# A decoder of six attentions and two feed-forward blocks in f32: a layer norm's scale and shift moved from the weights to the eviction of the transposed input, keys and values on lanes of their own, and a new order of work

## What was changed

It has four parts. (1) The `fold` and `folded` beats are gone. ScalarE evicts each `xT` in two halves of 128x128, each with scale = g and bias = b as per-partition operands. The weights stay as loaded; `k_bias` is made once per stage when its first keys come. (2) A transposed copy of x is loaded straight into `x_t` for A0, which has no `xT` beat any more; x itself is still loaded for the residual, and the loads of both are spread otherwise over the queues. (3) Each input has two lanes on TensorE, VectorE and ScalarE, one for the chain and one for keys and values, so that `K` and `V` can stand anywhere (symbols 0 to f for the chains, g to v for the keys, G to V for the pair masks). (4) All orders and places are written anew. TensorE's list has 1,584 beats.

```diff
-FOLDED = {"A1": ("Q",), "A2": ("Q",), "A3": ("Q",), "A4": ("Q",), "A5": ("Q", "K", "V"), "F0": ("H",), "F1": ("H",)}
-FOLD_IN = {"A0": ("A1",), "A1": ("F0", "A2"), "F0": (), "A2": ("A3",), "A3": ("A4",), "A4": ("A5",), "A5": ("F1",),
-           "F1": ()}
-def tensor_lane(x):
+def chain_of_tensor(x):
     for s in STAGES:
-        if x == 0:
-            yield from (("fold", t) for t in FOLD_IN[s])
-        yield "xT", s
+        if s != "A0":
+            yield "xT", s
         if s in FFN:
             yield from (("H", s, 0), ("H", s, 1), ("Y", s, 0), ("Y", s, 1))
             continue
...
+        yield from (("Q", s), ("S", s), ("mT", s), ("ST", s), ("shift", s))
         yield from (("PV", s, j) for j in range(GROUPS))
         yield from (("oT", s), ("nT", s), ("O", s))
+def keys_of_tensor(x):
+    for s in ATTN:
+        yield from (("K", s), ("V", s))
...
 TENSOR = """
-12435112212124110021100430022203111122220001100003403041212050201010210345204142411101444411554215415541521555000400
...
+gh21i12k0h101124i0111100221gi13gj002202203402il12502j0l1h54321h014452k01110441144112554h1gk203300ik14h15530353030502
...
+TENSOR_ORDER = in_turn(TENSOR, chain_of_tensor, keys_of_tensor)
...
+        def load_x_t(queue, x):
+            queue.dma_start(x_t[x][:], dram["x_t"][x:x + 1].rearrange("a (c p) n -> p (a c) n", p=128)
+                            ).then_inc(x_t_loaded[x], 16)
...
-                for x in FIRST[::2]:
-                    load_x(sp, x)
+                for x in FIRST:
+                    load_x_t(sp, x)
                 load_keys(sp)
                 load_stage(sp, "A1")
-                for x in FIRST[::2]:
-                    load_ctx(sp, x)
+                for x in FIRST:
+                    load_x(sp, x)
...
+                    elif kind == "load_x_t":
+                        sp.wait_ge(done["H"], nth(x - SETS, "H", "F1", 1))
+                        load_x_t(sp, x)
...
-                def shift_products(dst, s):
...
-                    if kind == "fold":
-                        shift_products(dst, s).then_inc(done["fold"], 1)
-                    elif kind == "xT":
-                        if s == "A0":
-                            pe.wait_ge(x_loaded[x], 16 * (x // SETS + 1))
-                        else:
-                            pe.wait_ge(done["x_hat"], nth(x, "x_hat", INPUT_LN[s]))
+                    if kind == "xT":
+                        pe.wait_ge(done["x_hat"], nth(x, "x_hat", INPUT_LN[s]))
                         transposes32(dst, x_hat[x], KC).then_inc(done["xT"], 1)
...
                 half = 2 * KC * D
                 act.dma_start(weights["A0"][:, 0:half], dram["weights_A0"][:, 0:half]).then_inc(first_loaded, 16)
-                for x in FIRST[1::2]:
-                    load_x(act, x)
                 act.dma_start(weights["A0"][:, half:], dram["weights_A0"][:, half:]).then_inc(stage_loaded["A0"], 16)
-                for x in FIRST[1::2]:
+                for x in FIRST:
                     load_ctx(act, x)
                 for x, kind, s, *part in SCALAR_ORDER:
                     if kind == "x_t":
-                        if s == "A0" and x >= SETS:
-                            act.wait_ge(done["H"], nth(x - SETS, "H", "F1", 1))
                         act.wait_ge(done["xT"], nth(x, "xT", s))
-                        nc.scalar.copy(x_t[x][:], bank((x, "xT", s))[:, 0:D].rearrange("p (c q) -> p c q", c=KC)
-                                       ).then_inc(done["x_t"], 1)
+                        act.wait_ge(stage_loaded[s], all_loaded(s))
+                        g, b = (column(s, LN[INPUT_LN[s]][k]) for k in ("g", "b"))
+                        for c in range(KC):
+                            ins = nc.scalar.activation(x_t[x][:, c, :], bank((x, "xT", s))[:, 128 * c:128 * c + 128], ACT.Identity,
+                                                       bias=b[:, c:c + 1], scale=g[:, c:c + 1])
+                        ins.then_inc(done["x_t"], 1)
...
-                        if s in FOLDED:
-                            act.wait_ge(bias_folded, STAGES.index(s))
+                        if s in biased:
                             for c in range(KC):
                                 ins = nc.scalar.activation(q_t[x][:, c, :], src[:, c, :], ACT.Identity,
-                                                           bias=q_bias[s][:, c:c + 1])
+                                                           bias=b_q[s][:, c:c + 1])
...
-                def fold_norm(x, s):
...
+                    if s not in biases_parted:
+                        part_biases(s)
...
                     if s == "A0":
+                        dve.wait_ge(x_loaded[x], 16 * (x // SETS + 1))
```

More of the change, by code:

```diff
@@ L159, in vector_lane, with keys_of_vector, masks_of_vector, chain_of_scalar @@
             yield "x_hat", n
-def scalar_lane(x):
+def keys_of_vector(x):
+    for s in ATTN:
+        if ATTN[s]["b"]:
+            yield from (("k_eo", s), ("v", s))
+def masks_of_vector(x):
+    yield "pairs", "in"
+def chain_of_scalar(x):
     for s in STAGES:
-        yield "x_t", s
+        if s != "A0":
+            yield "x_t", s
         if s in FFN:
             yield from (("h_t", s, 0), ("h_t", s, 1))
[L167 to L182, removed]
-        yield from (("square", n) for n in LNS_AFTER[s] if n in SQUARED)
-def pool_lane(x):
+        else:
+            yield "q_t", s
+            yield "m_t", s
+            yield from (("exp", s, j) for j in range(GROUPS))
+            yield "o_raw", s
+            yield "o_t", s
+        yield from (("square", n) for n in LNS_AFTER[s] if n in SQUARED)
+def keys_of_scalar(x):
+    for s in ATTN:
+        if not ATTN[s]["b"]:
+            yield from (("k_eo", s), ("v", s))
+def chain_of_pool(x):
     for s in STAGES:
@@ L275 @@
-310626461452734774747343343
-"""
-def in_turn(turns, lane):
-    left = [iter(list(lane(x))) for x in range(B)]
-    return [(x, *next(left[x])) for x in (int(digit, 16) for digit in "".join(turns.split()))]
-TENSOR_ORDER, VECTOR_ORDER, SCALAR_ORDER, POOL_ORDER, SYNC_ORDER = (
-    in_turn(t, lane) for t, lane in ((TENSOR, tensor_lane), (VECTOR, vector_lane), (SCALAR, scalar_lane),
-                                     (POOL, pool_lane), (SYNC, sync_lane)))
+01234567012345670156230741563207431652074106572310465723106301576203451762304230541726305471263450172653041276530142
@@ new lines, in in_turn @@
+def in_turn(turns, *lanes):
+    left = [iter(list(lane(x))) for lane in lanes for x in range(B)]
+    return [(n % B, *next(left[n])) for n in (SYMBOLS.index(symbol) for symbol in "".join(turns.split()))]
+TENSOR_ORDER = in_turn(TENSOR, chain_of_tensor, keys_of_tensor)
+VECTOR_ORDER = in_turn(VECTOR, chain_of_vector, keys_of_vector, masks_of_vector)
+SCALAR_ORDER = in_turn(SCALAR, chain_of_scalar, keys_of_scalar)
+POOL_ORDER = in_turn(POOL, chain_of_pool)
+SYNC_ORDER = in_turn(SYNC, loads_of_sync, pairs_of_sync, weight_of_sync)
@@ L443, in program @@
         x_loaded = sems("x_loaded")
+        x_t_loaded = sems("x_t_loaded")
         ctx_loaded = sems("ctx_loaded")
@@ L638, in _ @@
                 joined = [n for n in POST_NORM if residual_bias(FED_BY[n])]
+                joins = sorted(joined, key=lambda n: min(NTH[(y, "root", n)] for y in range(B)))
                 def join_shift(n):
@@ L646, in join_shift, with first_root @@
                                             ALU.add).then_inc(shifts_joined, 1)
+                def first_root(n):
+                    return min(nth(y, "root", n) for y in range(B))
                 def var_root(x, n):
@@ L1251 @@
     arrays["x"] = np.asarray(inputs["x"])
+    arrays["x_t"] = np.asarray(inputs["x"]).transpose(0, 2, 1)
     arrays["ctx_t"] = np.asarray(inputs["ctx_1024"]).transpose(0, 2, 1)
```

236 lines of the change are left out of this document (89 added, 147 removed).

## The computation

```
A0  self-attention, causal mask and a key mask, no biases      -> norm LN0
A1  attention to the context, key mask, no biases              -> norm LN1
F0  feed-forward 256 -> 1024 -> 256 with relu                  -> norm LN2
A2  attention to the context, mask per query and key, biases   -> norm LN3
A3  attention to the context, scores times a given 16x128x128 tensor,
    a mask of the same shape, biases                           -> norms LN4, LN5
A4  attention to the context, no mask, biases                  -> norm LN6
A5  self-attention, mask per query and key, biases             -> norm LN7
F1  feed-forward 256 -> 1024 -> 256 with gelu                  -> output
norm(x)      = (x - mean) / std * g + b          (g, b: 256 values each)
attention(x) = softmax(q k^T / 4 + mask) v w_o   (16 heads of 16 features)
```

## Baseline

| what | value |
|---|---|
| device time, median of 3 runs | 1144.33 us (1143.73 to 1145.36) |
| the profiled execution, first to last instruction (span) | 1145.2 us |
| the profiled execution's own time | not listed apart from its span; the three runs lie between 1.5 us below and 0.2 us above the span |
| TensorE, matmuls | 1111.5 us busy, 15,540 instructions |
| TensorE, weight loads | 939.9 us busy |
| VectorE | 685.4 us busy |
| ScalarE | 625.0 us busy |
| GpSimd | 210.3 us busy |

### Profiler output for the unedited kernel

One profiled execution on the slowest core, in us unless ns is written; L12 is line 12 of the kernel. 1 busy time (PEld: TensorE's weight loads), 2 busy tenths in 40 slices (PEclk: granted clock), 3 DMA queues, 4 the chain that ended last, 5 costly groups with the idle time before them and its releaser, 6 DMA issues.

```text
span 1145.2 us, 38130 instructions
## 1 busy us (share of the span) xinstructions
PE 1111.5 (97%) x15540; PEld 939.9 (82%) x15540; DVE 685.4 (60%) x1919; ACT 625.0 (55%) x1586; POOL 210.3 (18%) x319
## 2 busy tenths in 40 slices
PE   8899999999999999999999999999999999999998
PEld 6788888887878888888888888778888888877787
DVE  3364657689886445444667747864545556777651
ACT  3546544435446665645555655456655555655554
POOL 0021323121221011211222113111111221211200
PEclk9989999999999999999999999999999999999999
DMA  8610001111112000100111210111010001110000
GB/s 297 244 47 24 17 9 47 51 48 48 54 41 76 16 16 16 36 8 21 30 53 57 71 48 1 48 45 48 7 30 7 21 29 53 52 48 7 3 7 15
DMA packets 35914, 51.40 MB, mean 45 GB/s; under 512 B 5024, under 2 KB 29728, under 8 KB 32800
## 3 DMA queue, kind: packets, MB, share of 16 engines
q1 hardware_dynamic: 34208, 47.12, 12.1%
q10 hardware_dynamic: 1536, 1.84, 0.5%
HBM read 46.84 MB, written 2.10 MB: 43 GB/s over the span
## 4 chain that ended last, share of the span: by engine, by line
PE 80%; DVE 8%; issue 7%; POOL 2%; ACT 2%; DMA 1%; SPq 0%; ACTq 0%; POOLq 0%; DVEq 0%
PE bank L716 23%; PE bank L709 21%; PE bank L816 8%; PE bank L702 7%; PE bank L753 6%; PE bank L793 6%; PE bank L769 2%; DVE neg_max L1088 2%; PE bank L780 2%; PE bank L804 2%; POOL root L653 1%; PE bank L829 1%; PE bank L742 1%; DVE weight L1208 1%; DVE weight L1202 1%
## 5 line engine op out<-in xcount | busy, mean ns | idle before, releaser
L1088 DVE TENSOR_REDUCE neg_max<-bank 128x4 f32<-128x512 f32 x320 | 202.4, 683 | 66.2 <-PE bank L753 66.1
L653 POOL TENSOR_TENSOR root<-var_eps,halves 128x1 f32<-128x1 f32 x128 | 75.5, 591 | 754.8 <-DVE var_eps L1143 715.9
L982 ACT ACTIVATE exps_t<-bank 128x512 f32<-128x512 f32 x256 | 136.3, 605 | 27.4 <-PE bank L804 26.9
L716 PE MATMUL bank<-x_t,weights_A 128*128 128x128 f32 x1024 | 139.3, 286 | 1.6 <-ACT x_t L941 1.3
L716 PEld LDWEIGHTS bank<-x_t,weights_A 128*128 128x128 f32 x1024 | 128.1, 199 | 9.4 <-ACT x_t L941 2.8
L716 PE MATMUL bank<-x_t,weights_F 128*128 128x128 f32 x1024 | 124.7, 277 | 0.3
L716 PEld LDWEIGHTS bank<-x_t,weights_F 128*128 128x128 f32 x1024 | 119.5, 192 | 5.1 <-DVE neg_max L1088 2.2
L709 PE MATMUL bank<-weights_F,exps_t 128*128 128x256 f32 x512 | 121.1, 382 | 0.0
L816 PE MATMUL bank<-exps_t,v_one 128*32 128x128 f32 x3072 | 109.4, 278 | 4.0 <-issue 2.7
L753 PE MATMUL bank<-k_eo,q_t 32*128 32x256 f32 x1536 | 105.3, 389 | 0.3 <-issue 0.3
L709 PEld LDWEIGHTS bank<-weights_F,exps_t 128*128 128x128 f32 x512 | 93.4, 190 | 12.7 <-issue 1.2
(11 more groups left out here) (113 smaller groups left out, 1730.7 us busy)
## 6 DMA issues: line engine op xcount, KB each, us to landing
weight<-in_fside SPq DMA_DIRECT2D x16, 1024.0 KB, 4.9
weights_A<-in_weights_A SPq DMA_DIRECT2D x4, 1028.0 KB, 10.3
weights_F<-in_weights_F SPq DMA_DIRECT2D x2, 2054.0 KB, 14.8
pair_raw<-in_ik SPq DMA_DIRECT2D x64, 64.0 KB, 2.0
pair_raw<-in_ik_t SPq DMA_DIRECT2D x64, 64.0 KB, 2.0
drop_raw<-in_drop SPq DMA_DIRECT2D x16, 256.0 KB, 5.2
out<-x_sum SPq DMA_DIRECT2D x16, 128.0 KB, 1.7
x_hat<-in_x SPq DMA_DIRECT2D x13, 128.0 KB, 2.1
```

The costliest lines, as they stand in the source:

```text
L653: nc.gpsimd.tensor_tensor(root[x][:], var_eps[x][:], halves[:, e:e + 1], ALU.pow).then_inc(done["root"], 1)
L716: mm = nc.tensor.matmul(dst[:, 128 * f:128 * f + 128], w[:, c, 128 * f:128 * f + 128], tokens_t[:, c, :], start=(c == 0), stop=(c == KC - 1))
L982: nc.scalar.activation(dst, score_bank(x, "ST", s, j)[:], ACT.Exp, scale=DH ** -0.5).then_inc(done["exp"], 1)
L1088: nc.vector.tensor_reduce(neg_max[x][:, j, :], heads, AX_X, ALU.max, negate=True).then_inc(done["max"], 1)
```

## Forecast, written ahead of the run

TensorE was taken as the bound, busy 1111.5 of 1145.2 us. Gains of 13.4 + 8.9 + 3.4 + 2.2 + 27.1 + 16.5 = 71.5 gave 1073.7, stated as 1074 us; range 1060 to 1103.

## Timing with the edit

Change in run time: -4.2%.

The changed kernel takes 1096.4 us in the median of 4 runs (1094.8 to 1097.9), the kernel before 1144.0 beside it: a ratio of 0.9583, interval 0.9568 to 0.9597. It is faster by 4.2%, inside the range, and 22 us above the 1074 of the likeliest case.

What follows compares the result with a forecast made beforehand.

Steps and rivals of the forecast that it cites:

- case A: Whole kernel: the gains come as summed, 1074 us likeliest, 1060 to 1087; chance 0.70.
- B: Waits on TensorE stay, through VectorE's crowding in A3 or longer evictions: 1089, up to 1103 us; chance 0.17.
- C: Grouping TensorE's beats by shape saves nothing: 1101 us, up to 1118 with some waits; chance 0.08.
- Method: the list's cost from starts: TensorE's list, priced from beat starts with a price per shape change, costs 1083.0 us before without waits.
- Folds, 13.4: The seven folds on TensorE's list are all removed: 13.4 us saved.
- What the folds cause, 8.9: Behind large folds: 6.8 us lost to slow clock and 2.1 us waiting for VectorE's weights, all regained.
- Start, 3.4: A0's first K starts at 6.2 instead of 9.56 us: 3.4 us gained, bounds 2.5 and 3.9.
- Changes of shape, 27.1: Fewer tile-shape changes between TensorE's beats: 80.6 becomes 53.5 us, 27.1 less, bounds 0 and 36.
- ScalarE's eviction: Eviction of x_t in two halves, 0.48 us each: ScalarE goes from 625 to 670 us, hidden as work.
- The waits, 16.5: TensorE's waits behind the start fall from 41.5 to 25 us: 16.5 gained, bounds 0 and 30.
- Costed at nothing: queues: Sixteen x_t loads, 2 MB more on DMA queues idle for most of the span, issued by SyncE: no cost.
- case D: Slower: x_t loads blocked in SyncE's queue stall K of A0, ending above 1146.6 us; chance 0.03.

Runs made afterwards that it cites:

- The quickest version: The changed kernel with the pair masks of inputs 0, 3 and 1 moved later in VectorE's list: 1065.5 us, ratio 0.9315.
- the tail: Unused beats added behind all TensorE work of the changed kernel with input 0's mask later: shapes grouped 1188.2, alternating 1220.3 and 1220.4, with one-column products 1177.3 us.

## Review

### Why the prediction was right, and where it was not

It named the sign and a range that held, but the likeliest case was 22 us too low. The 1096.4 lies outside case A's own range, 1060 to 1087, which had the chance of 0.70. The stated range reaches it only because it was widened to 1103 for the doubts of B and C, and neither is what happened: in that the range held by luck. By its own steps:

- **Method: the list's cost from starts.** Right. Old prices on the new list give 1039.0, which is the prediction's 1083.0 less folds, changes of shape and the sixteen xT of A0; in the list after the median distance to the next beat, among beats of one shape, is 0.893 for K and Q, 0.866 for V and O, 1.787 for H, 1.729 for Y and 0.22 for xT, nT and PV, as priced. The quickest version is 15.7 of waits and the two ends around that sum.
- **Median from span.** A small slip. The prediction set the median 0.9 below the profiled span. In all later runs the time of an execution is 1.8 to 1.9 us above its own span (1097.86 and 1096.0), so the profiled execution of the kernel before took some 1147, and its waits are those of an execution 2.7 us above the median.
- **Folds, 13.4.** Right as work: 15,392 instructions.
- **What the folds cause, 8.9.** The narrow products do lower the clock, as the tail shows. But idle time stands ahead of such windows as well, and in the old order without folds the clock was low just as long. The term held only for a list without long waits: in the kernel after, the stalls gave back 3.7 of its 6.8; with three masks moved all of it is there. Its rule, three of three windows follow a fold, holds for two. The window at 251.0 opens 5.8 us behind the end of A5's fold (242.42 to 245.17) and right behind the idle time in which VectorE multiplies the weights, so the fold caused it, if at all, through that wait (row of the kernel before, as in the earlier trace rows):

```profile
248.00:251.00 3.00, 0.91 (x11) 1.00 0.00 0
```

- **Start, 3.4.** Right: the first K starts at 5.93, forecast 6.2; before 9.56.
- **Changes of shape, 27.1.** Right. The tail gives 0.18 for a pure change, so this term was not too large, and case C is out. By the rule that the prediction weighed from the Trainium skill, page "TensorE: Matmul & The Clock Gate", Part 3, The mechanism, as the prediction took it, full beats would have gained nothing in blocks; the 32 us don't agree with that. The same section also has a weight load pulled ahead when it goes to the background weight buffer, and the full matmuls 0.112 apart with loads of 0.192 are in line with this.
- **ScalarE's eviction.** Duration right (465 ns, forecast 480); the halves of a pair overlap, so that 224 of them are busy for 90.9 us and not 106, and ScalarE is at 646 instead of 670. "Hidden as work" holds to within 3.7 us in the new order. It would have been wrong by 15.6 in the old one.
- **The waits, 16.5.** This step failed: 25 us were to be left and 48.1 were. The ordinary waits are 15 to 16 us, better than the 25 kept. The crowd on VectorE, for which 6 were added, did come (two windows below): it is busy for 141.1 of 160 us, against 147 forecast, and for 95.0 of 100, which is the first half of the prediction's sign of being wrong. But it cost almost nothing: TensorE is busy for 98.4 of those 100 us, and waits for VectorE there for at most 0.5 us at a time. What cost was something else: one wait of 25.5 and one of 3.4 came, which no step of the prediction had. It compared the gaps between steps within one input, on TensorE's list. The pair masks stand in VectorE's list between two inputs' steps, and belong to no such pair of steps. What had to be asked is what each beat of VectorE's list waits for, its DMAs too, and which beats are queued behind it. The densest windows of VectorE in the kernel after, in the columns of the first windows:

```profile
190.00:350.00 160.00, 158.37 (x2398) 137.97 (x2396) 141.14 (x375) 91.79 (x247) 39.22 (x56) 1.00 0.21 70
225.00:325.00 100.00, 98.39 (x1411) 85.40 (x1411) 95.02 (x247) 56.24 (x151) 23.45 (x33) 1.00 0.23 77
```

- **Costed at nothing: queues.** The loads of x_t never made K wait for long (2.6 us in all by the page's row of L720, and 2.59 of them are the wait of the very first K), so case D is out. That the queue is idle "for most of the span" is true and missed the point: from 31 to 57 us the DMA engines are 89% busy, and there the mask's load came last.
- **Cases.** B gave the right size, 1089 to 1103, by another mechanism: waits that stay for a crowd or the evictions. The crowd was there and TensorE did not wait for it, so B was not right either.

### What to carry to other kernels

In a kernel with a written order for each engine, price the list from starts, then go through every list for beats that wait on a DMA, and ask for each when its load is issued, what stands ahead of it in that queue, and what is queued behind the beat: a beat whose result is needed only much later can stop everybody. A new order and a change of operations are not additive: the same eviction cost 15.6 us in one order and 3.7 in the other, and taking out 13.4 us of folds brought 3.1. A gain that rests on the clock is counted only where no wait of a few us remains ahead of it.

### What the hardware showed that was not expected

- A change of shape between neighbouring f32 beats costs 0.18 us on the average of full, row and column tiles, the same in both cyclic orders (32.1 and 32.2 us for 180 beats). What each single kind of change costs was not parted.
- 16 products (32 instructions) one column wide, with TensorE busy throughout, were followed by 3.4 or 6.8 us at the lower clock in 3 cases of 4.
- Eight loads of 64 KB took 14 us merely to issue on SyncE's queue (5.56 and 8.66) behind ten larger ones, while at 27.9 four of them took 1.91.
- VectorE was 95.0 us busy in 100 (225 to 325 in the kernel after) and TensorE 98.4 in the same 100: an engine so full need not hold the other up.
- Two evictions of 128x128 with scale and bias overlap: 0.81 us for the pair, where each is 0.465.
